# Attention scores as three products of split numbers, with the probabilities' division on GpSimd

### What is the reference?

```python
def rmsnorm(x, g, eps=EPS):
    var = jnp.mean(jnp.square(x), axis=-1, keepdims=True)
    return x * jax.lax.rsqrt(var + eps) * g
q = (hidden_states @ Wq).reshape(B, Sq, H, D)
k = (encoder_hidden_states @ Wk).reshape(B, Skv, H, D)
v = (encoder_hidden_states @ Wv).reshape(B, Skv, H, D)
q = rmsnorm(q, gq)
k = rmsnorm(k, gk)
scores = jnp.einsum('bqhd,bkhd->bhqk', q, k) * scale
...
x = x + _L1_xattn_ref(_layernorm(x, axis=-1), ctx_1024, L1_xattn_Wq, L1_xattn_Wk, L1_xattn_Wv, L1_xattn_Wo, L1_xattn_gq, L1_xattn_gk)
```

### What was edited?

The turned Q and K become fp32r (the high part, as ScalarE copies them from PSUM). VectorE computes their low parts from the same PSUM banks, and each score product becomes three products by `product3`. The probabilities' turning now waits for the low parts, as do the scores. VectorE only inverts the sums; the multiplication of the probabilities by them goes to GpSimd, one 128x512 operation for each head instead of two 128x256 ones. The new tiles take room from the experts of the next stage: four instead of six of them are loaded ahead, during attention.

```diff
-EXP_AHEAD = 6
+EXP_AHEAD = 4
...
-                   ("a_qT", [P, 2, HALF], F32), ("a_kT", [P, 2, HALF], F32)]
+                   ("a_qT", [P, 2, HALF], F32R), ("a_kT", [P, 2, HALF], F32R)]
...
+        qT_lo = sb("qT_lo", [P, 2, HALF], F32R)
+        kT_lo = sb("kT_lo", [P, 2, HALF], F32R)
...
                         for tile in range(2):
-                            mm = pe.matmul(bank(hh)[:, tile * L:(tile + 1) * L],
-                                           qT[:, n % 2, hh * L + tile * P:hh * L + (tile + 1) * P],
-                                           kT[:, n % 2, hh * L:(hh + 1) * L], start=True, stop=True)
+                            q = slice(hh * L + tile * P, hh * L + (tile + 1) * P)
+                            k = slice(hh * L, (hh + 1) * L)
+                            mm = product3(pe, bank(hh)[:, tile * L:(tile + 1) * L], (qT[:, n % 2, q], qT_lo[:, n % 2, q]),
+                                          (kT[:, n % 2, k], kT_lo[:, n % 2, k]), True, True)
                         mm.then_inc(sc_ps, 1)
...
                 def probabilities_turned(t, n):
                     for hh in range(HP):
                         pe.wait_ge(pn_s, HP * t + hh + 1)
                         if t < NUA - 1:
-                            pe.wait_ge((qT_s, kT_s)[hh], t + 2)
+                            pe.wait_ge((qT_lo_s, kT_lo_s)[hh], t + 2)
...
-                    pe.wait_ge(qT_s, t + 1)
-                    pe.wait_ge(kT_s, t + 1)
+                    pe.wait_ge(qT_lo_s, t + 1)
+                    pe.wait_ge(kT_lo_s, t + 1)
                     scores(t, t)
...
+                def normalised(t, n, hh):
+
+                    pool.wait_ge(rinv_s, HP * t + hh + 1)
+                    if t >= 2:
+                        pool.wait_ge(pT_ps, HP * (t - 2) + hh + 1)
+                    heads = slice(2 * hh, 2 * hh + 2)
+                    pool.tensor_tensor(pn[:, n % 2, heads, :], pe_[:, n % 2, heads, :],
+                                       rinv[:, n % 2, heads].unsqueeze(2).to_broadcast([P, 2, L]), ALU.mult).then_inc(pn_s, 1)
...
                 def step(i, n):
                     t = i * ATT_BODY + n
                     static = isinstance(i, int)
+                    if t < NUA:
+                        for hh in range(HP):
+                            normalised(t, n, hh)
...
-                def normalised(t, n, hh):
+                def sums_inverted(t, n, hh):
                     dve.wait_ge(exp_s, HP * t + hh + 1)
+                    if t >= 2:
+                        dve.wait_ge(pn_s, HP * (t - 2) + hh + 1)
                     dve.reciprocal(rinv[:, n % 2, 2 * hh:2 * hh + 2], rsum[:, n % 2, 2 * hh:2 * hh + 2]).then_inc(rinv_s, 1)
-                    dve.wait_ge(rinv_s, HP * t + hh + 1)
-                    for m in range(2 * hh, 2 * hh + 2):
-                        ins = dve.tensor_scalar(pn[:, n % 2, m, :], pe_[:, n % 2, m, :], rinv[:, n % 2, m:m + 1], None, ALU.mult)
-                    ins.then_inc(pn_s, 1)
+
+                def turned_lo(t):
+                    n = t % 2
+                    dve.wait_ge(qT_s, t + 1)
+                    dve.tensor_tensor(qT_lo[:, n, :], QT, qT[:, n, :], ALU.subtract).then_inc(qT_lo_s, 1)
+                    dve.wait_ge(kT_s, t + 1)
+                    dve.scalar_tensor_tensor(kT_lo[:, n, :], KT, gg[:, :], kT[:, n, :], ALU.mult, ALU.subtract).then_inc(kT_lo_s, 1)
...
+                turned_lo(0)
...
                         for hh in range(HP):
-                            normalised(t, n, hh)
+                            sums_inverted(t, n, hh)
+                        turned_lo(t + 1)
                         if t > 0:
                             values_out(t - 1, n - 1)
...
                     if not end:
-                        normalised(t, n, 1)
+                        sums_inverted(t, n, 1)
+                    if t < NUA - 1:
+                        turned_lo(t + 1)
...
                     if 2 <= t < NUA - 1:
                         residual(t - 2, n - 2)
```

More of the change, by code:

```diff
@@ L2329, in attention_block @@
         qk_ps, sq_s, ms, rr_s, qn_s, kn_s = (sem(n) for n in ("qk_ps", "sq_done", "ms_done", "rr_done", "qn_done", "kn_done"))
+        qT_lo_s, kT_lo_s = sem("qT_lo_done"), sem("kT_lo_done")
         turn_ps, qT_s, kT_s, sc_ps, max_s, exp_s, rinv_s, pn_s = (
@@ L2808, in step @@
                     if not end:
-                        normalised(t, n, 0)
+                        sums_inverted(t, n, 0)
                     if not t == 0:
```

### Where does the old version spend its time?

One profiled execution on the slowest core, in us unless ns is written; L12 is line 12 of the kernel. 1 busy time (PEld: TensorE's weight loads), 2 busy tenths in 40 slices (PEclk: granted clock), 3 DMA queues, 4 the chain that ended last, 5 costly groups with the idle time before them and its releaser, 6 DMA issues. The chain is left out here.

```text
span 778.1 us, 12365 instructions
## 1 busy us (share of the span) xinstructions
PE 709.1 (91%) x3966; PEld 563.1 (72%) x3966; DVE 574.5 (74%) x1095; ACT 443.1 (57%) x985; POOL 389.3 (50%) x331
## 2 busy tenths in 40 slices
PE   7798877999999997999999999999979888999965
PEld 2244333588888886799998988998868766888854
DVE  6999999756343366789898888888878987644446
ACT  3897774253443334777777667776743257645440
POOL 0699878145675554435353233223303167777740
PEclk9699999999999998999999999999989999999997
DMA  4747511210253700210202006000019322333328
GB/s 145 287 150 249 190 57 44 76 41 23 94 151 107 225 28 20 68 64 28 76 28 68 15 21 248 1 1 3 21 56 357 141 79 87 99 101 104 106 69 266
DMA packets 38824, 77.67 MB, mean 100 GB/s; under 512 B 5345, under 2 KB 20394, under 8 KB 37738
## 3 DMA queue, kind: packets, MB, share of 16 engines
q1 hardware_dynamic: 34088, 64.41, 24.4%
q0 software_dynamic: 4512, 12.33, 5.3%
q10 hardware_dynamic: 162, 0.14, 0.1%
HBM read 59.07 MB, written 17.79 MB: 99 GB/s over the span
## 5 line engine op out<-in xcount | busy, mean ns | idle before, releaser
L2571 ACT ACTIVATE a_p_exp<-psum,a_nmax 128x256 f32<-128x256 f32 x128 | 59.6, 471 | 57.3 <-DVE a_nmax L2740 57.3
L1207 PE MATMUL psum<-xT_hi,w_ring 128*128 128x512 f32 x256 | 86.1, 396 | 1.0 <-ACTq L292 0.7
L2670 POOL TENSOR_TENSOR a_rr<-a_ss,eps 128x8 f32<-128x8 f32 x32 | 6.5, 204 | 158.2 <-DVE a_ss L2721 158.2
L648 POOL TENSOR_TENSOR m_dbu<-m_du,m_b_all 128x1024 f32<-128x1024 f32 x31 | 73.5, 2388 | 9.5 <-DVE m_du L734 6.9
L742 DVE TENSOR_TENSOR_SCAN m_hst<-psum,m_dbu 128x1024 f32<-128x1024 f32 x32 | 73.0, 2281 | 0.0
L1343 POOL TENSOR_TENSOR f_h_lo<-f_hid,f_h_hi 128x512 fp32r<-128x512 f32 x34 | 44.4, 1307 | 43.1 <-ACT f_h_hi L1317 42.7
L394 PE MATMUL psum<-m_hc,ident 128*128 128x512 f32 x128 | 64.0, 624 | 0.0
L2434 PE MATMUL psum<-a_kT,a_qT 128*128 128x256 f32 x256 | 62.1, 386 | 1.4 <-ACT a_kT L2563 1.4
L2020 POOL DMA_INDIRECT expert_rows<-y_rows,f_puts_i x47 | 48.8, 1039 | 25.4 <-ACT y_rows L1973 15.3
L2015 POOL DMA_INDIRECT x_rows<-norm_rows,f_rows_i x47 | 46.9, 997 | 28.9 <-DVE f_rows_i L2173 14.9
L1317 ACT ACTIVATE f_h_hi<-f_hid 128x512 fp32r<-128x512 f32 (+1 forms) x34 | 21.5, 631 | 63.0 <-DVE f_hid L1454 44.8
(11 more groups left out here) (317 smaller groups left out, 2267.4 us busy)
## 6 DMA issues: line engine op xcount, KB each, us to landing
expert<-in_experts SPq DMA_DIRECT2D x16, 608.0 KB, 8.1
m_b_all<-b_rows SPq DMA_DIRECT2D x8, 1024.0 KB, 5.7
w_raw<-in_moe SPq DMA_DIRECT2D x20, 384.0 KB, 3.3
k_raw<-m_side SPq DMA_DIRECT2D x16, 256.0 KB, 2.0
a_keys<-k_raw SPq DMA_DIRECT2D x16, 256.0 KB, 2.7
norm_rows<-xn SPq DMA_DIRECT2D x8, 512.0 KB, 8.3
added<-expert_rows SPq DMA_DIRECT2D x16, 256.0 KB, 5.7
fold_in<-in_w_fold SPq DMA_DIRECT2D x8, 384.0 KB, 3.5
```

The source lines that it names most:

```text
L648: pool.tensor_tensor(dbu[:, k % DBU_RING, :, :], du[:, h, :, :], b_all[:, n:n + 1, :].to_broadcast([P, G, HALF]), ALU.mult).then_inc(dbu_r ...
L1207: mm = pe.matmul(dst, a[part], b[of], start=(k == 0 and i == 0), stop=(k == KD - 1 and i == 2), skip_group_check=True)
L2571: ins = act.activation(pe_[:, n % 2, m, :], bank(hh)[:, tile * L:(tile + 1) * L], ACT.Exp, bias=nmax[:, n % 2, m:m + 1], accum_out=rsum[:, ...
```

### What were the times without the change?

| what | value |
|---|---|
| time, median of 3 runs | 778.8 us (775.26 to 779.86) |
| span of the profiled execution | 778.1 us |
| first and last start of a score product | 308.7 and 570.4 us |
| one step, early (380 us) and late (450 us) | 7.94 and 8.65 us |
| 376 to 568 us (192 us): TensorE busy | 189.59 us |
| the same: VectorE, ScalarE, GpSimd busy | 165.87, 136.31, 65.39 us |
| granted TensorE clock in that stretch | 1.00 |
| probabilities times reciprocal sum, VectorE L2748 | 128 of 385 ns on average, 0.62 us for a pair undisturbed |
| keys times inverse roots (128x512), GpSimd L2678 | 1.04 us each |

### What happened to the run time?

Run time went up by 1.2%.

The changed kernel takes 789.0 us (788.21 to 789.96) where the kernel before takes 779.3 us beside it: 1.012 of it, 95% interval 1.0082 to 1.0159, so 9.7 us slower. The profiled spans are 787.8 and 778.1 us.

A forecast was written before the change was run, and what follows sets the result against it. TensorE was taken as the busiest engine of attention, in a ring with the others. Early steps (2 to 3 us, net of shorter scores), later steps (2 us) and the first split (about 1 us) summed to about plus 5 us: 784 us, between 774 and 794.

The forecast's parts named there:

- A slower kernel, 784 us, range 774 to 794: Whole kernel: about 5 us slower, with chances of 0.12 faster, 0.52 the same and 0.36 slower.
- The first split, put at about 1 us: Ahead of the attention loop: the first split of the turned Q and K adds about 1 us.
- About 0.2 us on each early step: Some 14 early attention steps: turning of the probabilities waits for the K split, less the scores' saving; 2 to 3 us.
- TensorE's saving was to be 0.1 to 0.2 us a step: Attention scores: split triples hold TensorE more briefly than fp32 products; at most 3 to 6 us over 32 steps.
- About 0.1 to 0.15 us on each late step: 17 later steps: residual sum follows the K split, some 0.7 us later; slack takes most, leaving 2 us.
- GpSimd has room: Attention steps: GpSimd can take two multiplications of the probabilities, about 1.04 us each.
- the experts loaded later are hidden: Next stage's experts: loading two of them later was held to be hidden, adding no time.
- the ring: Attention steps: VectorE splits, ScalarE turns out the copies, TensorE goes on; steps last 7.94 us, later 8.65 us.

### Why was the prediction right in sign and range, and where its steps were off?

**The main cause.** The loss of 9.7 us (779.3 to 789.0 us) comes from the two VectorE operations that split the turned Q and K. They stand between ScalarE's copies of these tiles and what TensorE and VectorE do next. With the splits left out and the low parts set to zero, all else of the change kept, the kernel took 777.0 us, 0.9973 of the kernel before (0.995 to 0.9997). With the splits left out only from step 2 on (steps counted from 0), the early and late steps were back at 7.94 and 8.65 us and the time at 782.9 us; what was left were the first steps.

**A slower kernel, 784 us, range 774 to 794: the direction held, the size fell short.** 789.0 us lies in the range, which reached 10 us to either side. The forecast loss was 5 us, the measured one 9.7 us. The 31 attention steps hold 8.2 us of it, and what they lost beyond the forecast lies in the first three; the other 1.5 us lie in code outside them that varies by more from profile to profile. That the total stayed in the range owes something to the range's width.

**The first split, put at about 1 us: this is the term that was mis-sized.** The first three steps grew from 22.50 to 27.00 us, 4.5 us. The prediction priced the two operations and not their place in VectorE's queue. Normalisation of Q for step 1 and two low parts of the normed x come first, so the first scores started 4.09 us after the start of ScalarE's copy of the turned K (the K copy below) instead of 0.83 us. With the splits ahead of these three the first scores started 2.48 us earlier, and the three steps took 24.99 us. TensorE's first products run at a granted clock of 0.5 (1.2 GHz) after its pause in either kernel; the earlier start was partly paid back there, since the clock then stood at 0.50 and 0.56 until 316 us.

**About 0.2 us on each early step: the size held, and the predicted path is one of two that tie.** A step took 8.13 instead of 7.94 us. The prediction let the turning of the probabilities wait 0.3 us for the K split, took off what the shorter scores save, and added 0.1 us for the values products, which would get VectorE's low parts later. The trace has both paths. The scores, which follow the turning, started 2.02 us after the K copy instead of 1.60 us; TensorE made up 0.22 us of that and was through with its products ahead of the values 0.20 us later than before. VectorE reached the low part of the attention output 1.40 us after the start of the K copy instead of 1.20 us, and so ended the last low part of the probabilities, which releases the values products, 0.19 us later. The two end within about 0.05 us of each other in both kernels (in the changed one TensorE at 389.42, its last start plus 0.12, and VectorE at 389.46), so which of them sets the longer step is not shown. With the splits left out from step 2 on it is VectorE's: TensorE was early there, waited 0.26 us for the low part, and the step took 7.94 us.

**TensorE's saving was to be 0.1 to 0.2 us a step: there, somewhat larger, and worth no time.** The rows that it was taken from, four plain scores in 1.54 us and one triple in 0.37 us, give only 1.54 - 4 x 0.37 = 0.06 us. The four scores alone save 0.04 us in an early step (1.54 to 1.50 us) and 0.19 us in a late one (1.62 to 1.43 us):

```profile
447.82 1.89 PE L2434 MATMUL psum<-a_kT,a_qT 128*128 128x256 f32 x8
449.44 0.50 PE L164 MATMUL psum<-a_pT_hi,a_c_hi 128*128 128x512 f32 x1
```

```profile
455.91 0.28 PE L164 MATMUL psum<-a_kT,a_qT 128*128 128x256 f32 x1
...
457.34 0.40 PE L164 MATMUL psum<-a_pT_hi,a_c_hi 128*128 128x512 f32 x1
```

The first pair is a late step of the kernel before, the second of the changed one; in each the second row is what follows the four scores. The rest of the saving is in that following product. Behind plain scores the first split product holds TensorE longer than behind the triples (the three split products that replace a plain one): in an early step 0.31 us (389.09 to 389.40, the kernel before) against 0.12 us (387.98 to 388.10, the changed one); the rows below are the second split product of each. With it the saving is 0.23 us in an early step and 0.30 us in a late one.

```profile
389.40 0.28 PE L165 MATMUL psum<-a_w_lo,xT_hi 128*128 128x256 f32 x1
```

```profile
388.10 0.28 PE L165 MATMUL psum<-a_w_lo,xT_hi 128*128 128x256 f32 x1
```

In neither kind of step was this saving worth time: without the splits but with the triples, early and late steps took just what they had taken with plain products. A TensorE that was 99% busy had looked like the bound of those steps, and shortening its work did not shorten them.

The Trainium skill ("FP8 and Floating Point Precision", section "TensorE Precision Notes") has a true fp32 product as four passes, so three products would be an estimated quarter less; the trace has 3% less in an early step and 12% less in a late one, with the product behind them 12% and 15%, and the measurement decides.

**About 0.1 to 0.15 us on each late step: held.** The late steps took 8.65 and 8.89 us in turn, 0.12 us more on average. The residual sum started 1.42 us instead of 0.54 us after the start of the K copy, and the output product followed right behind it. Most of the delay was taken up by slack, as forecast: the mean squares behind the residual sum had waited 0.87 us for ScalarE and started no later in the shorter steps. What was left reached the next step through TensorE's projections.

**GpSimd has room, and the experts loaded later are hidden: held.** The kernel before with only the multiplication moved to GpSimd took 1.0003 of its time (0.9972 to 1.0034). With the splits kept and the multiplication put back on VectorE the kernel took 793.7 us, so beside the splits its place on GpSimd saves about 4.7 us. Four experts ahead instead of six were also in the kernel that took 777.0 us.

**What stays open.** The spans outside the attention steps differ by 1.5 us between the two profiles; over all profiles that code varies by more, so nothing is read from it. After the first splits were moved ahead, 2.5 us of the first three steps remained. In that trace the scores of the first step still started 0.8 us later than in the kernel before, and the lower clock cost another 0.5 us: 24 products ran at 0.21 us each where the changed kernel has 19, and from the first score to the turning of Q it took 5.24 us, against 4.78 us in the changed kernel and 4.75 us before. The other 1.2 us are in the second and third step. In the third the turning of the probabilities waited 1.88 us for GpSimd's multiplication, which came behind two low parts of weights; that step took 8.66 us. With the splits left out from step 2 on it has none of its own and still took 8.65 us; with no splits at all it took 7.93 us. So the splits of the steps ahead of it delayed it; by which way they do so was not tried.

### What carries over to other kernels?

A busy share of 99% says that an engine is full, not that it sets the step: look at which record released it, and whether the work to be shortened is on the ring that closes the step. A split of a number costs its latency where its result, or the buffer it reads, is waited for; look for its place in the queue of its engine, above all ahead of a loop, where the operations in front of it are not those of a steady step.

### What was not expected of the hardware?

VectorE's pair of `tensor_scalar` multiplications took 1.07 us instead of 0.61 us when GpSimd subtracted at the same time; with the splits in place and the multiplication on VectorE this moved steps from 8.13 to 8.47 us. In the kernel before, a pair also took 1.07 us (at 384.72), and the steps of 7.94 us show nothing of it. The first fp32r product behind plain fp32 products held TensorE 0.31 us where one behind fp32r products held it 0.12 us. The split with a factor (`scalar_tensor_tensor` from PSUM, 512 columns) took 0.74 us where the plain subtraction took 0.69 us.
